# Softmax attention in a two-layer decoder: dividing P by its row sums ahead of its transposition, in place of scaling the product of P and V

## The diff under test

P is multiplied by the reciprocal of its row sums in place, per half tile, on VectorE (entry N of the plan), after the exponentials and ahead of the transposes. The transposed and copied reciprocals (entries "rec" and "rt"), the product `on`, and the separate entry "lo" are gone; pv is now read from its PSUM bank twice, as in the decay stage: ScalarE writes the high part, VectorE the remainder.

```diff
             for h in range(2):
+                if soft and 1 <= 2 * b + h <= 2 * B:
+                    plan.append(("N", *divmod(2 * b + h - 1, 2)))
                 if b < B:
                     plan.append(("S", b, h))
-                if soft and h == 0 and b >= 2:
-                    plan.append(("lo", b - 2, 0))
...
                     if h == 0 and 1 <= b <= B:
-                        plan += [("T", b - 1, 1), ("rec", b - 1, 0)]
+                        plan.append(("T", b - 1, 1))
                     if h == 0 and b >= 2:
                         plan.append(("out", b - 2, 0))
-                    if h == 0 and 1 <= b <= B:
-                        plan.append(("rt", b - 1, 0))
...
@@ GpSimd @@
-                elif what == "rec":
-                    pool.wait_ge(rec_done, b + 1)
...
-                    pool.tensor_copy(spread[:, :].rearrange("p (j r d) -> p j r d", r=4, d=D), by_head).then_inc(spread_done, 1)
...
@@ ScalarE @@
-                elif what == "rt":
+                elif what == "pv":
                     act.wait_ge(pp_full, place[e] + 1)
-                    act.activation(rts[:, :], bank_of(e), ACT.Copy).then_inc(free_a, 1)
-                elif what == "pv":
-                    if soft:
-                        wait_freed(act, e)
-                        act.activation(oth[:, b % 2, :], on[:, b % 2, :], ACT.Copy).then_inc(oth_done, 1)
...
+                    act.activation(oth[:, b % 2, :], bank_of(e), ACT.Copy).then_inc(pp_hi, 1)
...
@@ VectorE @@
-                elif what == "rec":
-                    dve.wait_ge(exp_done, 2 * b + 2)
-                    dve.reciprocal(rec[:, b % 2, :], sums[:, b % 2, :]).then_inc(rec_done, 1)
-                elif what == "pv" and soft:
-                    dve.wait_ge(free_a, act_frees[("rt", b, 0)])
-                    dve.tensor_tensor(on[:, b % 2, :], bank, rts[:, :], ALU.mult).then_inc(free_d, 1)
+                elif what == "N":
+                    dve.wait_ge(exp_done, u + 1)
+                    ch.link(dve.reciprocal(rec[:, h, :], sums[:, h, :]))
+                    by_head = rec[:, h, :].unsqueeze(2).broadcast_to((P, 8, P))
+                    dve.tensor_tensor(pr[:, h, :, :], pr[:, h, :, :], by_head, ALU.mult).then_inc(p_scaled, 1)
                 elif what == "pv":
                     dve.wait_ge(pp_hi, hi_of[e])
                     dve.tensor_tensor(otl[:, b % 2, :], bank, f32(oth[:, b % 2, :]), ALU.subtract).then_inc(free_d, 1)
-                elif what == "lo":
-                    dve.wait_ge(oth_done, b + 1)
-                    dve.tensor_tensor(otl[:, b % 2, :], on[:, b % 2, :], f32(oth[:, b % 2, :]),
-                                      ALU.subtract).then_inc(otl_done, 1)
...
@@ TensorE @@
                 elif what == "T":
-                    pe.wait_ge(exp_done, u + 1)
+                    pe.wait_ge(p_scaled, u + 1)
...
-                elif what == "rt":
-                    pe.wait_ge(spread_done, b + 1)
-                    for j in range(4):
-                        m = pe.transpose(bank[:, j * P:(j + 1) * P], spread[:, j * P:(j + 1) * P], S.ident[:, :])
...
                 elif what == "out":
-                    if soft:
-                        pe.wait_ge(otl_done, b + 1)
-                    else:
-                        wait_freed(pe, ("pv", b, 0))
+                    wait_freed(pe, ("pv", b, 0))
```

More of the change, by code:

```diff
@@ L203, in attention_phase @@
             nb = sb("nb", [P, 2, 8])
-            sums, rec = sb("sums", [P, 2, H]), sb("rec", [P, 2, H])
-            spread = sb("spread", [P, DM])
-            rts, on = sb("rts", [P, DM]), sb("on", [P, 2, DM])
+            sums, rec = sb("sums", [P, 2, 8]), sb("rec", [P, 2, 8])
             maskr, identr = sb("maskr", [P, P], F32R), sb("identr", [P, P], F32R)
@@ L241, in attention_phase @@
         s_full, max_done, exp_done = sem("s_full"), sem("max_done"), sem("exp_done")
-        pt_full, pt_done, rec_done, spread_done = sem("pt_full"), sem("pt_done"), sem("rec_done"), sem("spread_done")
-        oth_done, otl_done = sem("oth_done"), sem("otl_done")
+        pt_full, pt_done, p_scaled = sem("pt_full"), sem("pt_done"), sem("p_scaled")
         ve_done, rs_done, dve_chain, act_chain = sem("ve_done"), sem("rs_done"), sem("dve_chain"), sem("act_chain")
@@ L293, in attention_phase @@
             j = k
-            while e[0] in ("x", "c") and act_plan[j - 1][0] in ("S", "lo"):
+            while e[0] in ("x", "c") and act_plan[j - 1][0] in ("S", "N"):
                 act_plan[j], act_plan[j - 1] = act_plan[j - 1], act_plan[j]
                 j -= 1
-        banked = [e for e in plan if e[0] in ("x", "c", "q", "k", "v", "rt", "pv", "out")]
+        banked = [e for e in plan if e[0] in ("x", "c", "q", "k", "v", "pv", "out")]
         place = {e: k for k, e in enumerate(banked)}
-        by_act = [e for e in banked if e[0] == "rt" or kind == "decay" and e[0] == "k"]
+        by_act = [e for e in banked if kind == "decay" and e[0] == "k"]
         by_dve = [e for e in banked if e not in by_act]
@@ L303, in attention_phase @@
         dve_frees = {e: k + 1 for k, e in enumerate(by_dve)}
-        halved = [e for e in banked if e[0] in ("x", "c") or not soft and e[0] == "pv"]
+        halved = [e for e in banked if e[0] in ("x", "c") or e[0] == "pv"]
         hi_of = {e: k + 1 for k, e in enumerate(halved)}
@@ L391, in _ @@
                     bias_row(b, h)
-                elif what == "rec":
-                    pool.wait_ge(rec_done, b + 1)
-                    if b >= 1:
-                        pool.wait_ge(pp_full, place[("rt", b - 1, 0)] + 1)
-                    by_head = rec[:, b % 2, :].rearrange("p (r j) -> p j r", j=4).unsqueeze(3).broadcast_to((P, 4, 4, D))
-                    pool.tensor_copy(spread[:, :].rearrange("p (j r d) -> p j r d", r=4, d=D), by_head).then_inc(spread_done, 1)
                 elif what == "out":
@@ L477, in _ @@
                         a = act.activation(pr[:, h, c, :], S.bank[2 * h + c // 4][:, (c % 4) * P:(c % 4 + 1) * P], ACT.Exp,
-                                           bias=nb[:, h, c:c + 1], accum_out=sums[:, b % 2, 8 * h + c:8 * h + c + 1])
+                                           bias=nb[:, h, c:c + 1], accum_out=sums[:, h, c:c + 1])
                     a.then_inc(exp_done, 1)
@@ L490, in _ @@
                     act.activation(S.ahead.krh[:, :], S.ahead.kr, ACT.Copy).then_inc(kr_hi, 1)
-                elif what == "rt":
+                elif what == "pv":
                     act.wait_ge(pp_full, place[e] + 1)
-                    act.activation(rts[:, :], bank_of(e), ACT.Copy).then_inc(free_a, 1)
-                elif what == "pv":
-                    if soft:
-                        wait_freed(act, e)
-                        act.activation(oth[:, b % 2, :], on[:, b % 2, :], ACT.Copy).then_inc(oth_done, 1)
-                    else:
-                        act.wait_ge(pp_full, place[e] + 1)
-                        act.activation(oth[:, b % 2, :], bank_of(e), ACT.Copy).then_inc(pp_hi, 1)
+                    act.activation(oth[:, b % 2, :], bank_of(e), ACT.Copy).then_inc(pp_hi, 1)
         @block.vector
```

## The computation

```python
# layer 0: grouped attention (the mask is added, not -inf)
scores = einsum('btkgd,bskd->bkgts', qg, k) * D ** -0.5 + tril(ones)
p = softmax(scores, axis=-1)
out = einsum('bkgts,bskd->btkgd', p, v).reshape(B, T, C) @ wo.T + bo
x = layernorm(x + out)
...
# layer 1: causal cross attention to ctx
scores = where(tril, einsum('bhqd,bhkd->bhqk', qh, kh) / sqrt(HD), finfo.min)
out = einsum('bhqk,bhkd->bhqd', softmax(scores, axis=-1), vh)
x = layernorm(x + out.reshape(b, sq, H) @ Wout.T)
```

## Where the time went without the edit

| | |
|---|---|
| time, median of 3 runs | 2157.64 us (2154.11 to 2159.69) |
| profiled execution | 2153.53 us, span 2151.7 us |
| TensorE busy | 1954.9 us, 91% of the span |
| VectorE busy | 1044.1 us, 49% |
| ScalarE busy | 712.3 us, 33% |
| GpSimd busy | 384.7 us, 18% |
| grouped stage: first and last row maximum | 37.7 and 257.4 us |
| causal stage: first and last row maximum | 1350.9 and 1568.4 us |

### Its profile

How to read it: one execution, slowest core, us unless ns; L and a number is a source line. 1 busy time by engine, 2 the same in 40 slices (tenths; PEclk the granted TensorE clock), 3 DMA queues, 4 the chain that set the end, 5 groups by cost and what they waited for, 6 DMA issues and landing times. The chain is left out here.

```text
span 2151.7 us, 32697 instructions
## 1 busy us (share of the span) xinstructions
PE 1954.9 (91%) x12124; PEld 1589.5 (74%) x12124; DVE 1044.1 (49%) x1836; ACT 712.3 (33%) x2275; POOL 384.7 (18%) x339
## 2 busy tenths in 40 slices
PE   8999878999999979999799997999979889899991
PEld 6677566788888757877678875777758668799990
DVE  5666753455555455333435445677755132222224
ACT  4455624334444432112221111455542121233332
POOL 2111100000000046000101100000104600554335
PEclk9999998999999989999999998999999889999996
DMA  7210142000000022000290002000014200544257
GB/s 231 58 41 17 26 141 93 1 1 1 1 1 1 1 89 74 1 0 0 70 380 21 1 1 69 1 1 1 2 45 163 78 1 0 208 142 164 82 112 202
DMA packets 69247, 135.62 MB, mean 63 GB/s; under 512 B 13041, under 2 KB 30833, under 8 KB 67185
## 3 DMA queue, kind: packets, MB, share of 16 engines
q1 hardware_dynamic: 43248, 96.02, 12.9%
q0 software_dynamic: 7888, 27.94, 4.4%
q10 hardware_dynamic: 17968, 9.71, 1.7%
HBM read 90.36 MB, written 43.29 MB: 62 GB/s over the span
## 5 line engine op out<-in xcount | busy, mean ns | idle before, releaser
L1305 PE MATMUL banks<-ternary_xth,ternary_wq 128*128 (+1 forms) x352 | 140.1, 398 | 4.3 <-DVE ternary_wq L1235 2.9
L1305 PE MATMUL banks<-ternary_xtl,ternary_wq 128*128 (+1 forms) x352 | 138.4, 393 | 0.0
L97 PE MATMUL banks<-latent_vh,latent_cth 128*128 128x512 f32 x256 | 104.2, 407 | 3.5 <-DVE latent_ctl L1013 3.5
L97 PE MATMUL banks<-weights,expert_xgh 128*128 x312 | 104.5, 335 | 2.4 <-DVE expert_xgl L1912 2.4
L477 ACT ACTIVATE causal_pr<-banks,causal_nb 128x128 f32<-128x128 f32 x256 | 89.9, 381 | 50.4 <-DVE causal_nb L597 50.4
L477 ACT ACTIVATE gqa_pr<-banks,gqa_nb 128x128 f32<-128x128 f32 x256 | 89.9, 382 | 47.7 <-DVE gqa_nb L597 47.7
L99 PE MATMUL banks<-weights,expert_xgl 128*128 x312 | 101.3, 325 | 0.0
L98 PE MATMUL banks<-weights,expert_xgh 128*128 x312 | 101.2, 324 | 0.0
L98 PE MATMUL banks<-latent_vl,latent_cth 128*128 128x512 f32 x256 | 100.2, 391 | 0.0
L99 PE MATMUL banks<-latent_vh,latent_ctl 128*128 128x512 f32 x256 | 100.1, 391 | 0.0
L931 POOL TENSOR_TENSOR latent_rs<-latent_ve,mhalf 128x1 f32<-128x1 f32 x16 | 8.8, 549 | 492.6 <-DVE latent_ve L176 492.6
(11 more groups left out here) (437 smaller groups left out, 5487.1 us busy)
## 6 DMA issues: line engine op xcount, KB each, us to landing
x_slots<-decay_zeros SPq DMA_DIRECT2D x39, 256.0 KB, 3.1
y_slots<-decay_zeros SPq DMA_DIRECT2D x39, 256.0 KB, 3.3
expert_xin<-x_slots SPq DMA_DIRECT2D x39, 256.0 KB, 2.8
y_slots<-expert_ys SPq DMA_DIRECT2D x39, 256.0 KB
weights_raw<-in_expert_experts SPq DMA_DIRECT2D x4, 2176.0 KB, 9.6
gqa_tw<-in_ternary_w ACTq DMA_DIRECT2D x4, 2112.0 KB, 11.1
ternary_raw<-in_ternary_w SPq DMA_DIRECT2D x11, 768.0 KB, 4.2
expert_raw<-in_expert_experts POOLq DMA_DIRECT2D x3, 2176.0 KB, 10.0
```

Of the source, the lines that this page charges most:

```text
L97: pe.matmul(out, wh, xh, start=first, stop=False, **kw)
L1305: a = pe.matmul(dst[:, :], wq[:, j, m, c * P:(c + 1) * P], x[:, c, toks], start=c == 0 and n == 0, stop=c == C - 1 and n == 1)
```

## Measured

The edit cost 1.8% of the run time.

The changed kernel takes 2198.65 us (median of 9 runs, 2191.17 to 2204.17) against 2159.34 us for the kernel before in the same series (10 runs): a ratio of 1.0183, 95% interval 1.0163 to 1.0204, some 39 us slower. The range of the prediction, 2180 to 2228 us, holds it.

The account below looks back on a forecast made before the run. The prediction took TensorE to set the pace in both softmax attentions before, and the engines to run in turn after; 30 us more in late tiles and 15 us in projected ones led to 2202 us, range 2180 to 2228.

Parts of the forecast that it names:

- the 1.22 us that the prediction had taken from the reduction beside it: VectorE, each half tile: the new product over 1,024 columns priced like the 1,024-column reduction, 1.22 us.
- A late tile goes from 10.8 to 14.5 us, 30 us in all: Late softmax tiles: VectorE, ScalarE and TensorE run in turn, 3.7 us more for some four tiles per stage, 30 us.
- 0.6 us more per projected tile, 15 us in both stages: Twelve tiles with projections per stage: later evictions outweigh gap filling and dropped transposes, 0.6 us more each, 15 us.
- the named reason: Tiles with projections: evictions of X, K and V behind the maximum come later and hold the two projection banks.
- The removed transposes give 0.6 us a tile, 19 us: TensorE, both softmax stages: four dropped transposes per tile give back 0.6 us each tile, 9.6 us busy per stage.
- TensorE sets the pace of the late tile before: Late causal tile before the change: TensorE sets the pace at 10.81 us; VectorE waits for its products before the residual.
- The scaling costs because it stands ahead of the next maximum: VectorE's order: a half's scaling, about 1.5 us, waits for its exponentials and stands ahead of the next half's maximum.

## Afterwards

### Why the prediction was right in its time, and where its steps were off

The main cause is as forecast: dividing P by its sums ahead of the transposition puts a VectorE pass of 1.22 us per half tile on the chain that sets the pace of both softmax stages. With the reciprocal and the product left out, and all else of the change kept, the kernel took 2117.97 us, 0.9821 of the kernel before, against 1.0183 with them. So the scaling costs 78 us of 2156 (the kernel before in those runs), and the rest of the change gives 38 us back. The pass itself is measured at 1,225 ns, the 1.22 us that the prediction had taken from the reduction beside it. The Trainium skill, page "VectorE: DVE Perf Modes", section "The TRN2 errata", gives (N + 151) / 0.96 ns for a float32 sum of two tensors; for 1,024 columns that makes an estimate of 1,224 ns, and the 1,225 ns of this product agree.

Two more kernels take the 78 us apart. With the reciprocal and the product cut to 8 columns, written to an unused tile, and the transposes not waiting, the kernel took 2128.52 us: 10 us for the wait and the small instructions. With the full product, still written to the unused tile, it took 2164.98 us: 40 us for the length of the pass in VectorE's order, some 0.6 us of each pass's 1.05 us difference. The transposes' wait for the scaling makes the last 28 us, and in that part TensorE's clock, told below, has a share. VectorE as a whole had room: it is busy for half of the span. What counts is that in these stages its pass stands in series with what the other engines wait for, and that in the half of a tile that also holds the residual and the statistics its own instructions then leave no gap: with the wait gone and the full pass left, they ran for 5.94 us in a row.

Point by point:

(A late tile is one of the last four of a stage, where no projections are left to fill gaps; a projected tile is one of the twelve ahead of them.)

- *A late tile goes from 10.8 to 14.5 us, 30 us in all, by a chain of scaling, transposes, output projection, residual in the first half and scaling, maximum, exponentials, high part, remainder in the second.* The chain was right: 7.26 and 6.73 us, 13.99 us in a tile whose output projection ran at the upper clock level, against 7.6 and 6.9 predicted. The four late tiles of both stages lost 34.6 us, but only 23.5 us of it by this chain.
- *Missing term: TensorE's clock.* The forecast had nothing for it. Behind the new waits ahead of the transposes (1.3 to 2.9 us in the late tiles) the output projection of five of the eight late tiles ran with matmuls of 0.63 us in place of 0.39, the lower of TensorE's two levels, and it lies on the chain. With nothing changed but dummy transposes in these waits, the granted clock over the end of the grouped stage rose from 0.83 to 1.00, the late tiles took 11.1 us less and the kernel 2181.97 us, 16 us less by the ratios. The Trainium skill, page "TensorE: Matmul & The Clock Gate", section "What's actually happening", says that the throttled state is the default and that activity releases it; the kernel with the dummy transposes agrees, since work with no use of its own raised the granted clock and bought the time back.
- *0.6 us more per projected tile, 15 us in both stages.* Mis-sized: it measured 3.0 us in all, and the term at fault is what the rest of the change gives back. By the kernel with the scaling left out that is 29.2 us in the projected tiles, 1.2 us a tile in place of 0.6; the scaling takes 32.2 us there, 1.3 us a tile against the 1.2 that the forecast amounts to (0.6 net and 0.6 given back). The causal stage lost 11.0 us, and there the named reason is seen: TensorE's waits for evictions of K and V rose from 1.7 to 11.2 us. They are 3.2 us with the scaling left out and 11.7 us with the full product written to the unused tile, so they go with the length of the pass. Not all of the 11.0 us is waiting, as the granted clock over these tiles fell too, from 0.98 to 0.95. The grouped stage gained 8.0 us; the next point shows where.
- *The removed transposes give 0.6 us a tile, 19 us.* Half of what came: without the scaling it was 38 us. The trace of the kernel before shows a part of what else went. Its transposes of the reciprocals (L736) waited for GpSimd and for a bank, and matmuls at the lower clock followed:

```profile
51.96 0.63 PE L736 MATMUL banks<-ident,gqa_spread 128*128 128x128 f32 x4 [2.24 <-POOL gqa_spread L397]
...
55.97 0.63 PE L98 MATMUL banks<-gqa_xgl,gqa_wqh 128*128 128x512 f32 x1
...
102.96 0.63 PE L736 MATMUL banks<-ident,gqa_spread 128*128 128x128 f32 x4 [2.83 <-DVE X L627]
...
106.79 0.63 PE L98 MATMUL banks<-gqa_xgl,gqa_wqh 128*128 128x512 f32 x1
```

  In the changed kernel these places run at 0.39 to 0.40 us. Over the five half-tile steps around them, from the third to the fifth and from the ninth to the twelfth row maximum of the grouped stage, the kernel before takes 47.5 us, the kernel without scaling 33.6 us and the changed kernel 37.4 us. So this part, with clock and waits together, is 13.9 of the 38 us, and it is where the changed kernel's grouped stage gained; the remainder of the 38 us is not taken apart.
- *TensorE sets the pace of the late tile before.* Inexact: its output projection waited 0.46 us for the remainder, and with four transposes fewer per tile and no scaling a late tile still took 10.46 us. There the chain of maximum, exponentials, high part and remainder takes 5.59 us, the output projection 3.01 and the residual with its statistics 1.86, which is the whole tile; the scaling was inserted in that chain.
- *The scaling costs because it stands ahead of the next maximum.* Only half of the reason. With the maximum moved ahead of the scaling, and the same work, the kernel took 2222.01 us: on TensorE the next scores stand behind the transposes, so the scaling was still on the chain, now behind the maximum and with the next scores behind it.

The time, 2198.65 us against a forecast of 2202, thus rests on a right mechanism and on errors that cancelled: 12 us too much in the projected tiles and 6 to 7 us too much for the late chain, against some 11 us of clock in the late tiles that were not in the sum. How close the number came is in part luck. The two or three us that remain lie at the ends of the stages and between runs.

### What to carry to other kernels

A division may be moved to any place where it is algebraically free, but its price is the place: on [queries x keys] ahead of a transposition it is a long pass between two engines that wait for each other, on the product with V it was a shorter one, which with its transposed reciprocals cost 38 us here, against 78. Before such a move, write down the chain of one tile at the stage where nothing else fills the gaps, add the pass wherever it stands on that chain, and follow each engine's program order (what stands behind the new wait) as well as the data. And where the chain leaves TensorE waiting, look in the trace for matmuls at the lower clock behind waits like that, and price them from those rows.

### What the runs showed of the hardware

TensorE fell to the lower of its two clock levels behind short waits here, before the change as after it: behind waits of 2.24 and 2.83 us in the kernel before and of 2.87 us in the changed one, matmuls of 512 columns took 0.63 in place of 0.39 us. The wait just ahead does not tell by itself when it happens: in the late tiles of the changed kernel an output projection ran at 0.63 us a matmul behind transposes that had waited 1.38 us, and another at 0.39 us behind transposes that had waited 1.33 us; with the product cut to 8 columns 0.63 us was seen behind a wait of 1.09 us. Some 10 or 16 transposes of 128 columns with no use, put into these waits, raised the granted clock over the end of the grouped stage from 0.83 to 1.00 and made the kernel 16 us faster by the ratios, where some 11 us had been expected.
